# Powers of a state-space kernel: turns as float and rounding, against turns as fixed-point int32 and a shift

## The chip, the cores and the metric

One core of one Trainium2 chip. The metric is device time in microseconds (us), the median of the runs shown. Lower is better.

## What is computed

`x` is 32 sequences of 64 heads by 1024 positions. Two residual steps follow each other:

```python
# step 1, per head h with N = 64 modes: a long convolution
dtA = (-exp(log_A_real) + 1j * A_imag) * exp(log_dt)[:, None]
Ct  = (C_re + 1j * C_im) * (exp(dtA) - 1) / A
K   = 2 * einsum('hn,hnl->hl', Ct, exp(dtA[:, :, None] * arange(1024))).real
x   = x + (causal_conv(x, K) + x * D[:, None]) * (arange(1024) < length)
# step 2, per sequence b: a linear layer with a low-rank part of its own
x   = x + x @ W.T + bias + 2.0 * (x @ A[slot[b]].T) @ B[slot[b]]
```

The change concerns the complex exponential. For a mode with angle theta and a position j, the kernel needs cos and sin of theta * j. [...]

## The kernel before, in words

Positions are cut into ND = 8 blocks of Q = 128. The 64 heads are worked in eight sets of G = 8 heads. For each set q the kernel makes `pows`, 128 partitions (64 modes twice: cosine in the lower half, sine in the upper) by 8 heads by 129 positions: the magnitude times the sine of the turns. From it come a transform `psV` (L431) that is copied to `vin`, the injection of x into block states `psU` (L445), copied to `st`, the first block of the convolution kernel (`make_k`, L459), and later the outputs (L523). Sets 0 and 1 (16 heads) go another way: their whole kernel is formed by `make_k_direct` (L473), stored to DRAM, read back as shifted windows (512 KB a head), and convolved by `direct` (L488). After all sets, a loop over 16 tiles does the linear layer on TensorE (L582 to L602).

The engines run programs of their own, and their order is written out by hand; an instruction waits on counting semaphores, and everything behind it on its engine waits as well.

- **The turns of a set** are made in the order GEN = 2, 0, 3, 4, 5, 1, 6, 7 in three buffers `turn[0..2]` that go round, so the turns of the fourth set and later wait for the powers of three sets before. ScalarE writes them, one instruction a head (`turns`, L618): position times `freq` plus an offset of 0.25 or 0.5.
- **Whole turns** are dropped in two operations. For sets 2, 0, 3 and 4 VectorE rounds into `pows` (`whole`, L868: add and subtract 1.5 * 2^23) and subtracts (`fraction`, L873). For sets 5, 1, 6 and 7 ScalarE adds the rounding constant (`rounded`, L630) and VectorE subtracts (`fraction_of_rounded`, L879).
- **Sine, magnitude, powers:** ScalarE takes the sine in place (`sines`, L635). VectorE writes the magnitude into `pows` (`magnitude`, L886, behind the fraction, as the rounded numbers lie there) and multiplies by the sine (`powers`, L894). `rotation` (L901) spreads coefficients for the transform.
- **Scans:** VectorE runs three scans over block states, two sets each (2 and 3, then 4 and 5, then 6 and 7), L934 to L942. The operations of later sets stand between their steps (`beside_a`, `beside_b`). A scan waits for the copies of u of both its sets (`copy_u`, L654).
- **TensorE** starts with WARM = 22 filler matmuls (L531) as soon as VectorE has written the arguments of `modes` (L981), then comes the transform of set 2, its injection, the direct k of set 0, WARM_GAP = 8 fillers (L536), then the transform of set 3, which waits for the powers of set 3 and for the row of k of set 0 to be copied. Outputs wait for the copy of y of two steps before (`take_y`, L690).
- **ScalarE's order** up to the first scan stands in L704 to L734. The copies of k rows (`k_rows`, L667, L669) release SyncE's store of a kernel to DRAM and the windows (L309, L318), and TensorE's next transform (`krow_ready`).
- **SyncE** issues loads and stores in one order; the windows 0 to 3 follow the store of set 0's rows. **GpSimd** makes nine small products (L1231 to L1235) as soon as `freq_ready` is 2; VectorE waits for three of them at L1009.

```python
            pe.wait_ge(lam_args, 1)
            for _ in range(WARM):
                pe.matmul(psV[:, 0, 0:256], cst[:, C_EYE:C_EYE + P], cst[:, 0:256], start=True, stop=True)
            make_v(2, 0)
            inject(2)
            make_k_direct(0, 2)
            for _ in range(WARM_GAP):
                pe.matmul(psY[:, 1, 0:256], cst[:, C_EYE:C_EYE + P], cst[:, 0:256], start=True, stop=True)
            make_v(3, 1)
```

Of the kernel before, what the change touches and what calls it, by code (L numbers as in the profile page):

```python
# [36 lines left out]
G = 8  # L37
# [5 lines left out]
WARM = 22  # L43
WARM_GAP = 8
PI = 3.141592653589793
TWO_PI = 6.2831850
ROUND = 12582912.0
LOG2E = 1.4426950408889634
# [5 lines left out]
C_J, C_EYE, C_M2, C_OFF, C_OFFX, C_LPOS, C_EXP, C_BM, C_SEL, C_FIRST, C_ROUND, C_END = (  # L54
    0, 129, 257, 321, 322, 323, 331, 355, 483, 485, 486, 487)


def constants():
# [7 lines left out]
    c[:, C_OFF] = np.where(p < N, 0.25, 0.5)  # L66
# [6 lines left out]
    c[:, C_ROUND] = ROUND  # L73
# [6 lines left out]
def conv_then_lora(nc, xT, xB, par, dvec, lens, slots, wT, bias2, loraA, loraB, consts, out):  # L80
# [5 lines left out]
    with ExitStack() as ctx:  # L86
# [16 lines left out]
        turn1 = sb("turn1", [P, G, Q], stack=early)  # L103
# [14 lines left out]
        turn2 = sb("turn2", [P, G, Q], stack=before)  # L118
# [22 lines left out]
        turn0 = sb("turn0", [P, G, Q], stack=one)  # L141
# [16 lines left out]
        turn = [turn0, turn1, turn2]  # L158
        zero = sa[0:2 * G, 0:4, :].rearrange("p a b -> p (a b)")
# [47 lines left out]
        whole_ready = sem("whole_ready")  # L207
# [71 lines left out]
        BY_ACT = (5, 1, 6, 7)  # L279
# [332 lines left out]
        def _(act):  # L612
            def turns(q, part=range(G)):

                if gen_at[q] > 2:
                    act.wait_ge(pows_ready, gen_at[q] - 2)
                for c in part:
                    a = act.activation(turn[gen_at[q] % 3][:, c, :], cst[:, C_J + 1:C_J + NJ], ACT.Identity,  # L618
                                       bias=cst[:, C_OFF:C_OFF + 1], scale=freq[:, q * G + c:q * G + c + 1])
                if c == G - 1:  # L620
                    a.then_inc(turn_ready, 1)

            def rounded(q):

                act.wait_ge(turn_ready, gen_at[q] + 1)
                if q in (1, 6):
                    act.wait_ge(k_made, k_at[0 if q == 1 else 1] + 1)
                if q == 7:
                    act.wait_ge(y_ready, y_done(2))
                act.activation(pows[PB[q]][:, :, 1:NJ], turn[gen_at[q] % 3][:], ACT.Identity,  # L630
                               bias=cst[:, C_ROUND:C_ROUND + 1]).then_inc(whole_ready, 1)
# [76 lines left out]
            act.wait_ge(freq_ready, 2)  # L708
# [25 lines left out]
            turns(5, range(4, G))  # L734
            rounded(5)
# [6 lines left out]
            rounded(1)  # L742
# [10 lines left out]
            rounded(6)  # L753
# [5 lines left out]
            rounded(7)  # L759
# [89 lines left out]
        def _(dve):  # L849
# [15 lines left out]
            def whole(q):  # L865

                dve.wait_ge(turn_ready, gen_at[q] + 1)
                dve.tensor_scalar(pows[PB[q]][:, :, 1:NJ], turn[gen_at[q] % 3][:], ROUND, -ROUND, ALU.add,  # L868
                                  ALU.add).then_inc(whole_ready, 1)

            def fraction(q):
                dve.wait_ge(whole_ready, gen_at[q] + 1)
                dve.tensor_tensor(turn[gen_at[q] % 3][:], turn[gen_at[q] % 3][:], pows[PB[q]][:, :, 1:NJ],  # L873
                                  ALU.subtract).then_inc(frac_ready, 1)

            def fraction_of_rounded(q):

                dve.wait_ge(whole_ready, gen_at[q] + 1)
                dve.scalar_tensor_tensor(turn[gen_at[q] % 3][:], pows[PB[q]][:, :, 1:NJ], -ROUND,  # L879
                                         turn[gen_at[q] % 3][:], ALU.add, ALU.subtract).then_inc(frac_ready, 1)  # L880
# [10 lines left out]
            def powers(q):  # L891
                dve.wait_ge(sin_ready, gen_at[q] + 1)
                dve.wait_ge(mag_ready, gen_at[q] + 1)
                dve.tensor_tensor(pows[PB[q]][:, :, 1:NJ], pows[PB[q]][:, :, 1:NJ], turn[gen_at[q] % 3][:],  # L894
                                  ALU.mult).then_inc(pows_ready, 1)
# [80 lines left out]
            dve.wait_ge(freq_ready, 2)  # L976
# [77 lines left out]
            whole(0)  # L1054
# [8 lines left out]
            dve.tensor_scalar(d_dir[:], d_sb[:, 0:ND_DIR, :], cst[:, C_FIRST:C_FIRST + 1], None,  # L1063
                              ALU.mult).then_inc(d_dir_ready, 1)
# [17 lines left out]
            def beside_a(d, after):  # L1082
                if (d, after) == (2, 0):
                    fraction_of_rounded(5)
# [6 lines left out]
                if (d, after) == (4, 1):  # L1091
                    fraction_of_rounded(1)
# [5 lines left out]
            def beside_b(d, after):  # L1098
                if (d, after) == (1, 1):
                    fraction_of_rounded(6)  # L1100
# [5 lines left out]
                if (d, after) == (3, 0):  # L1106
                    fraction_of_rounded(7)
# [109 lines left out]
        def _(pool):  # L1217
# [10 lines left out]
            pool.wait_ge(freq_ready, 2)  # L1228
# [48 lines left out]
```

## Time and profile before

| | |
|---|---|
| median of 3 runs | 348.24 us (347.62 to 348.36) |
| the profiled execution, its own time | 349.14 us |
| its span in the trace | 347.3 us |
| mean granted clock of TensorE | 0.994 of full speed |
| busy: TensorE, VectorE, ScalarE | 327.1, 271.6, 135.2 us |
| L618, turns on ScalarE, 64 instructions | 25.6 us |
| L868 and L873, rounding and subtracting on VectorE, 4 each | 2.7 and 4.9 us |
| L630 and L879, rounding on ScalarE, subtracting on VectorE, 4 each | 4.6 and 4.9 us |
| L531 and L536, filler matmuls, 44 and 16 records | 11.6 and 3.7 us |
| chain that ended last, shares of the span | TensorE 69%, VectorE 21%, ScalarE 5% |

Times of the trace count from the start of the span. A float32 matmul leaves two records. In a timeline, the figure in brackets is the idle time of the engine before the instruction, and what ended it. In the chain of waits each piece was released by the one above it. The busy time of one instruction includes its latency; instructions of one engine that don't wait for each other overlap by about 0.1 us, so what one costs in a queue is the distance of two starts.

### The profile page before, as it was taken

Reading aid. Unit: us, or ns where it says so; the run is one execution under the profiler, and the core shown is the slowest. Engines: PE = TensorE matmul, PEld = TensorE weight load, DVE = VectorE, ACT = ScalarE, POOL = GpSimd, SP = SyncE. Lnnn points to the kernel's source line nnn. Section 1 sums busy time; section 2 is a strip of 40 time slices with the busy share of each in tenths; the row PEclk is TensorE's granted clock in tenths of the full one; section 3 lists DMA queues with packets and bytes.
Section 4 is the critical chain, followed back from the end, with each engine's and each line's share of the span. In section 5 each row is a group of like instructions: output and inputs, shape, how many; then the busy total and the mean of one; then the engine's idle time right before and its main releaser. Section 6 shows DMA issues by size and latency. Waiting matters only on the chain.

```text
span 347.3 us, 5515 instructions
## 1 busy us (share of the span) xinstructions
PE 327.1 (94%) x1884; PEld 272.8 (79%) x1884; DVE 271.6 (78%) x440; ACT 135.2 (39%) x241; POOL 5.2 (1%) x18
## 2 busy tenths in 40 slices
PE   0698999999999989799999999999999999999996
PEld 0597998989999979677777787787787778778774
DVE  6999898989999989597786696687678669669620
ACT  5979758975433357322202211211220221121111
POOL 0500000000000000000000000000000000000000
PEclk9999999999999999899999999999999999999999
DMA  7901987029736345024134233233322423322011
GB/s 232 414 12 48 324 241 245 0 71 369 294 122 235 132 126 172 5 91 143 70 99 142 76 106 121 86 117 100 109 107 86 150 76 106 121 91 103 19 60 60
DMA packets 23596, 45.83 MB, mean 132 GB/s; under 512 B 2764, under 2 KB 13468, under 8 KB 22174
## 3 DMA queue, kind: packets, MB, share of 16 engines
q1 hardware_dynamic: 23362, 45.37, 38.7%
q10 hardware_dynamic: 220, 0.28, 0.2%
q8 instruction: 8, 0.13, 0.2%
q14 instruction: 6, 0.05, 0.0%
HBM read 37.15 MB, written 8.50 MB: 131 GB/s over the span
## 4 chain that ended last, share of the span: by engine, by line
PE 69%; DVE 21%; ACT 5%; issue 3%; DMA 1%; ACTq 0%; DVEq 0%
PE psU L594 18%; PE psU L582 18%; PE psU L598 17%; PE psV L531 3%; DVE st L939 3%; DVE sx L937 3%; DVE sa L934 3%; ACT turn L618 3%; PE psY L588 3%; DVE st L942 3%; DVE sx L936 2%; PE psU L602 2%; PE psU L445 2%; PE psV L431 1%; PE psY L518 1%
## 5 line engine op out<-in xcount | busy, mean ns | idle before, releaser
L816 ACT ACTIVATE res<-psU 128x512 f32<-128x512 f32 x32 | 19.1, 598 | 139.9 <-PE psU L602 139.9
L582 PE MATMUL psU<-w_hi,xs_hi 128*128 128x512 f32 x256 | 64.0, 402 | 2.0 <-ACT xs_hi L834 2.0
L598 PE MATMUL psU<-w_lo,xs_hi 128*128 128x512 f32 x256 | 64.8, 395 | 0.0
L594 PE MATMUL psU<-w_hi,xs_lo 128*128 128x512 f32 x256 | 64.0, 402 | 0.0
L582 PEld LDWEIGHTS psU<-w_hi,xs_hi 128*128 128x128 f32 x256 | 49.1, 192 | 14.2 <-issue 2.3
L594 PEld LDWEIGHTS psU<-w_hi,xs_lo 128*128 128x128 f32 x256 | 46.9, 188 | 13.3 <-issue 3.2
L598 PEld LDWEIGHTS psU<-w_lo,xs_hi 128*128 128x128 f32 x256 | 48.2, 188 | 11.5
L1186 DVE COPY h_sum<-psY 32x128 f32<-32x128 f32 x16 | 4.5, 279 | 45.1 <-PE psY L588 45.1
L488 PE MATMUL psY<-x,window 128*128 128x256 f32 (+7 forms) x256 | 37.7, 307 | 0.0
L488 PEld LDWEIGHTS psY<-x,window 128*128 128x128 f32 x256 | 36.4, 191 | 1.6 <-issue 0.8
L1155 DVE TENSOR_TENSOR zt<-x,mask 128x1024 f32 (+1 forms) x15 | 29.9, 1996 | 0.5
L518 PE MATMUL psY<-x,toep 128*128 128x256 f32 x80 | 24.2, 384 | 2.1 <-ACT x L690 2.1
L618 ACT ACTIVATE turn<-cst,freq 128x128 f32<-128x128 f32 x64 | 25.6, 483 | 1.2 <-ACT krow L669 1.2
L690 ACT ACTIVATE x<-psY 128x512 f32<-128x512 f32 x28 | 16.5, 594 | 22.3 <-PE psY L488 13.2
L803 ACT ACTIVATE xs_hi<-xt 128x1024 fp32r<-128x1024 f32 x15 | 15.9, 1060 | 22.0 <-DVE xt L1158 22.0
L531 PE MATMUL psV<-cst 128*128 128x256 f32 x44 | 11.6, 432 | 11.4 <-DVE modes L981 11.4
L523 PE MATMUL psY<-st,pows 128*128 128x224 f32 x80 | 21.7, 352 | 0.0
L1165 DVE TENSOR_TENSOR xs_lo<-xt,xs_hi 128x1024 fp32r<-128x1024 f32 x16 | 19.6, 1226 | 1.4 <-ACT xs_hi L834 0.4
L1177 DVE TENSOR_TENSOR b_stk<-b_raw,b_stk 32x1024 fp32r<-32x1024 f32 x16 | 19.5, 1217 | 0.6
L531 PEld LDWEIGHTS psV<-cst 128*128 128x128 f32 x44 | 9.7, 222 | 13.0 <-issue 11.3
L1158 DVE TENSOR_TENSOR xt<-xt,zt 128x1024 f32<-128x1024 f32 x15 | 18.4, 1225 | 1.6
L445 PE MATMUL psU<-x,vin 128*128 128x224 f32 x96 | 19.5, 357 | 0.0
(140 smaller groups left out, 394.4 us busy)
## 6 DMA issues: line engine op xcount, KB each, us to landing
x<-xT SPq DMA_DIRECT2D x8, 1024.0 KB, 9.6
window<-kdir SPq DMA_DIRECT2D x16, 512.0 KB, 5.1
xt<-xB SPq DMA_DIRECT2D x16, 512.0 KB, 3.3
out<-res SPq DMA_DIRECT2D x32, 256.0 KB, 2.0
toep<-kpad SPq DMA_DIRECT2D x6, 512.0 KB, 6.9
w_raw<-wT SPq DMA_DIRECT2D x1, 2048.0 KB, 16.4
w_raw<-wT SPq DMA_DIRECT2D x2, 1024.0 KB, 4.7
a_raw<-loraA SPq DMA_DIRECT2D x32, 64.0 KB, 1.8
```

Of the source, the lines that this page charges most:

```text
L445: mm = pe.matmul(psU[:, c, 0:(ND - 1) * B], vin[:, c, :], x[:, q * G + c, 0:(ND - 1) * B], start=True, stop=True)
L488: mm = pe.matmul(psY[:, at % 2, k * 256 + lag * B:(k + 1) * 256], window[:, i % 4, lag * Q:lag * Q + Q], x[:, i, 0:(ND - lag) * B], start= ...
L518: pe.matmul(psY[:, at % 2, k * 256:(k + 1) * 256], toep[g % 2][:, c, :], x[:, g * G + c, :], start=True, stop=False)
L523: mm = pe.matmul(psY[:, at % 2, k * 256 + B:(k + 1) * 256], pows[PB[g]][:, c, 1:NJ], states(g)[:, c, :, :].rearrange("p d b -> p (d b)"), ...
L531: pe.matmul(psV[:, 0, 0:256], cst[:, C_EYE:C_EYE + P], cst[:, 0:256], start=True, stop=True)
L582: pe.matmul(acc[:, cols], xs_hi[u][:, c, :], w_hi[:, c, cols], start=(c == 0), stop=False)
L594: pe.matmul(acc[:, cols], xs_lo[u][:, c, :], w_hi[:, c, cols], start=False, stop=False)
L598: pe.matmul(acc[:, cols], xs_hi[u][:, c, :], w_lo[:, c, cols], start=False, stop=False)
L618: a = act.activation(turn[gen_at[q] % 3][:, c, :], cst[:, C_J + 1:C_J + NJ], ACT.Identity, bias=cst[:, C_OFF:C_OFF + 1], scale=freq[:, q * ...
L1155: dve.tensor_tensor(zt[:], z, m, ALU.mult).then_inc(z_masked, 1)
L1165: dve.tensor_tensor(xs_lo[u][:].rearrange("p d f -> p (d f)"), xt[u][:].rearrange("p d b h -> p (d b h)"), xs_hi[u][:].rearrange("p d f -> ...
L1177: dve.tensor_tensor(b_stk[u][64:96, :], b_raw[u][:], b_stk[u][0:32, :].bitcast(F32), ALU.subtract).then_inc(b_ready, 1)
```

## The change

Turns are written by ScalarE as int32 in units of 2^-24 turn, with the sign reversed. The rate of a mode, made by two more small operations on VectorE and one more that replaces `freq` in the turns, is reduced to its fraction of a turn first, so that 128 times it fits in an int32. One VectorE operation shifts left by 8 bits in place: whole turns leave at the top, and what is left is the fraction in units of 2^-32 turn, as a signed number. The sine reads int32 and scales it to radians; its output is float in the same buffer. The eight roundings and the eight subtractions go; eight shifts come. The magnitude no longer waits for the fraction. The fillers go from 22 and 8 to 18 and 3. ScalarE's order is changed up to the first scan, and set 5's turns are no longer written in two parts; VectorE's order is changed in the same stretch. `freq_ready` is waited for at 3 in place of 2, on ScalarE, VectorE and GpSimd.

```diff
-WARM = 22
-WARM_GAP = 8
+WARM = 18
+WARM_GAP = 3
+TURN = 16777216.0
+WRAP = 8
+TURNS_TO_RADIANS = -6.2831850 / 4294967296.0
...
-    c[:, C_OFF] = np.where(p < N, 0.25, 0.5)
+    c[:, C_OFF] = np.where(p < N, -0.25, -0.5) * TURN
...
+        rate = tmp[:, 19 * H:20 * H]
...
                     a = act.activation(turn[gen_at[q] % 3][:, c, :], cst[:, C_J + 1:C_J + NJ], ACT.Identity,
-                                       bias=cst[:, C_OFF:C_OFF + 1], scale=freq[:, q * G + c:q * G + c + 1])
+                                       bias=cst[:, C_OFF:C_OFF + 1], scale=rate[:, q * G + c:q * G + c + 1])
...
-            def rounded(q):
...
             def sines(q):
                 act.wait_ge(frac_ready, gen_at[q] + 1)
-                act.activation(turn[gen_at[q] % 3][:], turn[gen_at[q] % 3][:], ACT.Sin,
-                               scale=-TWO_PI if q in BY_ACT else TWO_PI).then_inc(sin_ready, 1)
+                act.activation(turn[gen_at[q] % 3][:].bitcast(F32), turn[gen_at[q] % 3][:], ACT.Sin,
+                               scale=TURNS_TO_RADIANS).then_inc(sin_ready, 1)
...
-            act.wait_ge(freq_ready, 2)
+            act.wait_ge(freq_ready, 3)
             turns(2)
...
-            turns(3)
+            turns(3, range(0, 4))
+            sines(0)
             copy_v(2)
-            sines(0)
-            turns(4)
+            turns(3, range(4, G))
+            turns(4, range(0, 2))
+            sines(3)
+            turns(4, range(2, 6))
             k_rows(0)
-            sines(3)
             copy_u(2)
-            turns(5, range(0, 4))
+            turns(4, range(6, G))
             copy_v(3)
             sines(4)
             copy_u(3)
             k_rows(2)
             k_rows(3)
-            turns(5, range(4, G))
-            rounded(5)
+            turns(5)
...
             turns(1)
-            rounded(1)
             k_rows(4)
...
             k_rows(1)
-            rounded(6)
             take_y(2, 0)
...
             take_y(2, 3)
-            rounded(7)
             take_y(3, 0)
...
-            def whole(q):
-            def fraction(q):
-            def fraction_of_rounded(q):
+            def wrap(q):
+                dve.wait_ge(turn_ready, gen_at[q] + 1)
+                t = turn[gen_at[q] % 3][:]
+                dve.tensor_scalar(t, t, WRAP, None, ALU.logical_shift_left).then_inc(frac_ready, 1)
 
             def magnitude(q):
                 dve.wait_ge(modes_ready, 1)
-                dve.wait_ge(frac_ready, gen_at[q] + 1)
+                if q in (1, 6):
+                    dve.wait_ge(k_made, k_at[0 if q == 1 else 1] + 1)
+                if q == 7:
+                    dve.wait_ge(y_ready, y_done(2))
...
+            mark(dve.tensor_scalar(col(20), theta, TURN / (2 * PI), None, ALU.mult))
+            raw = mark(dve.tensor_scalar(col(21), theta, TURN / (2 * PI), ROUND * TURN, ALU.mult, ALU.add))
             dve.tensor_scalar(freq[:], theta, 1.0 / (2 * PI), None, ALU.mult).then_inc(freq_ready, 1)
+            dve.wait_ge(dve_step, raw)
+            dve.scalar_tensor_tensor(rate, col(21), -ROUND * TURN, col(20), ALU.add, ALU.subtract).then_inc(freq_ready, 1)
             dve.tensor_scalar(are, ea, -1.0, None, ALU.mult).then_inc(freq_ready, 1)
...
-            whole(2)
             lag1 = mark(dve.tensor_scalar(lag_turn[:, 1, :], lag_turn[:, 0, :], -ROUND, None, ALU.add))
-            fraction(2)
+            wrap(2)
...
             powers(2)
-            whole(0)
+            wrap(0)
...
-            fraction(0)
...
             powers(0)
-            whole(3)
-            fraction(3)
+            wrap(3)
+            magnitude(3)
             rotation(3)
-            magnitude(3)
             powers(3)
-            whole(4)
-            fraction(4)
+            magnitude(4)
             rotation(4)
-            magnitude(4)
+            wrap(4)
             powers(4)
```

Between the steps of the first two scans `wrap(5)`, `wrap(1)`, `wrap(6)` and `wrap(7)` take the places of `fraction_of_rounded`. The small product `d_dir` on VectorE moves up ahead of the lag products of set 0.

## Rows read from the trace of the kernel before

**Rows 1.** The page, busy us (share of the span) xinstructions:
```profile
PE 327.1 (94%) x1884; PEld 272.8 (79%) x1884; DVE 271.6 (78%) x440; ACT 135.2 (39%) x241; POOL 5.2 (1%) x18
```

**Rows 2.** The chain of waits, 11 to 40 us (start us, us, what):
```profile
11.37 11.65 PE psV L531 x44
23.02 1.78 PE psV L431 x16
24.80 3.15 PE psU L445 x16
...
28.52 3.65 PE psY L536 x16
...
33.20 2.02 PE psV L431 x16
...
39.41 0.69 DVE sa L934
```

**Rows 3.** Groups of instructions by form (| busy us, mean ns | idle before, releaser):
```profile
L618 ACT ACTIVATE turn<-cst,freq 128x128 f32<-128x128 f32 x64 | 25.6, 483 | 1.2 <-ACT krow L669 1.2
...
L635 ACT ACTIVATE turn<-turn 128x1024 f32<-128x1024 f32 x8 | 8.4, 1052 | 2.5 <-DVE turn L879 2.5
...
L873 DVE TENSOR_TENSOR turn<-turn,pows 128x1024 f32<-128x1024 f32 x4 | 4.9, 1220 | 0.1
...
L630 ACT ACTIVATE pows<-turn,cst 128x1024 f32<-128x1024 f32 x4 | 4.6, 1148 | 0.1
...
L868 DVE TENSOR_SCALAR pows<-turn 128x1024 f32<-128x1024 f32 x4 | 2.7, 685 | 0.0
...
L964 DVE TENSOR_SCALAR tmp<-tmp 128x128 int32<-128x128 f32 x1 | 0.2, 226 | 0.0
```

**Rows 4.** TensorE's timeline, 59 to 144 us (start us, us, ... [idle before <-releaser]):
```profile
59.48 2.02 PE L431 MATMUL psV<-rot,pows 128*128 128x128 f32 x16 [0.64 <-ACT krow L669]
...
74.13 0.70 PE L518 MATMUL psY<-x,toep 128*128 128x256 f32 x2 [0.55 <-ACT x L690]
...
128.25 0.70 PE L518 MATMUL psY<-x,toep 128*128 128x256 f32 x2 [1.51 <-ACT x L690]
...
143.45 5.54 PE L582 MATMUL psU<-w_hi,xs_hi 128*128 128x512 f32 x16 [1.97 <-ACT xs_hi L834]
```

**Rows 5.** VectorE's timeline, 8 to 127 us:
```profile
8.13 0.20 DVE L973 TENSOR_SCALAR freq<-tmp 128x64 f32<-128x64 f32 x1
8.24 0.19 DVE L974 TENSOR_SCALAR tmp<-tmp 128x64 f32<-128x64 f32 x1
...
21.19 1.22 DVE L894 TENSOR_TENSOR pows<-pows,turn 128x1024 f32<-128x1024 f32 x1
...
26.41 1.23 DVE L894 TENSOR_TENSOR pows<-pows,turn 128x1024 f32<-128x1024 f32 x1
...
58.79 1.22 DVE L879 SCALAR_TENSOR_TENSOR turn<-pows,turn 128x1024 f32<-128x1024 f32 x1 [0.93 <-ACT pows L630]
...
100.77 0.69 DVE L934 TENSOR_TENSOR sa<-st,lam_own 128x512 f32<-128x512 f32 x1
...
125.34 1.22 DVE L1129 TENSOR_TENSOR b_stk<-scratch 2x1024 fp32r<-2x1024 f32 x1
```

**Rows 6.** ScalarE's timeline, 24 to 101 us:
```profile
24.84 0.60 ACT L644 ACTIVATE vin<-psV 128x512 f32<-128x512 f32 x1 [0.29 <-PE psV L431]
...
29.35 0.36 ACT L667 ACTIVATE krow<-psV 128x254 f32<-128x254 f32 x1
...
99.25 0.92 ACT L654 ACTIVATE st<-psU 128x896 f32<-128x896 f32 x1 [0.60 <-PE psU L445]
```

**Rows 7.** Tile window, issues of 32.4 to 33.0 us, and their landing:
```profile
L318 SPq DMA_DIRECT2D window<-kdir x2: 343/388/434, 32.4 to 32.8; - x2
...
DMA to landing us min/median/max: 3.9/4.8/5.7
```

**Rows 8.** Windows of 1 us (us, PE busy, granted clock, DMA share, GB/s):
```profile
145.00:146.00 1.00, 1.00 (x4) 0.50 0.00 0
```

More of the change, by code:

```diff
@@ L53 @@
 MA, MB = 8, 16
-C_J, C_EYE, C_M2, C_OFF, C_OFFX, C_LPOS, C_EXP, C_BM, C_SEL, C_FIRST, C_ROUND, C_END = (
-    0, 129, 257, 321, 322, 323, 331, 355, 483, 485, 486, 487)
+C_J, C_EYE, C_M2, C_OFF, C_OFFX, C_LPOS, C_EXP, C_BM, C_SEL, C_FIRST, C_END = (
+    0, 129, 257, 321, 322, 323, 331, 355, 483, 485, 486)
 def constants():
@@ L72, in constants @@
     c[:, C_FIRST] = p % 32 == 0
-    c[:, C_ROUND] = ROUND
     c[3 * 32, C_SEL] = 1.0
@@ L102, in conv_then_lora @@
         vin = sb("vin", [P, G, P], stack=early)
-        turn1 = sb("turn1", [P, G, Q], stack=early)
+        turn1 = sb("turn1", [P, G, Q], I32, stack=early)
         coef_lag = sb("coef_lag", [P, HD + 3, ND], stack=early)
@@ L117, in conv_then_lora @@
         lag_turn = sb("lag_turn", [P, 3, HD], stack=before)
-        turn2 = sb("turn2", [P, G, Q], stack=before)
+        turn2 = sb("turn2", [P, G, Q], I32, stack=before)
         before.close()
@@ L140, in conv_then_lora @@
         one = ExitStack()
-        turn0 = sb("turn0", [P, G, Q], stack=one)
+        turn0 = sb("turn0", [P, G, Q], I32, stack=one)
         pows = [None] * NPB
@@ L206, in conv_then_lora @@
         turn_ready = sem("turn_ready")
-        whole_ready = sem("whole_ready")
         frac_ready = sem("frac_ready")
@@ L278, in conv_then_lora @@
         split_at = {g: n for n, g in enumerate((2, 3, 0, 1, 4, 5, 6, 7))}
-        BY_ACT = (5, 1, 6, 7)
         CG = 4
@@ L893, in powers @@
                 dve.wait_ge(mag_ready, gen_at[q] + 1)
-                dve.tensor_tensor(pows[PB[q]][:, :, 1:NJ], pows[PB[q]][:, :, 1:NJ], turn[gen_at[q] % 3][:],
-                                  ALU.mult).then_inc(pows_ready, 1)
+                dve.tensor_tensor(pows[PB[q]][:, :, 1:NJ], pows[PB[q]][:, :, 1:NJ],
+                                  turn[gen_at[q] % 3][:].bitcast(F32), ALU.mult).then_inc(pows_ready, 1)
             def rotation(q):
@@ L972, in _ @@
             dve.wait_ge(rates_ready, 2)
+            mark(dve.tensor_scalar(col(20), theta, TURN / (2 * PI), None, ALU.mult))
+            raw = mark(dve.tensor_scalar(col(21), theta, TURN / (2 * PI), ROUND * TURN, ALU.mult, ALU.add))
             dve.tensor_scalar(freq[:], theta, 1.0 / (2 * PI), None, ALU.mult).then_inc(freq_ready, 1)
+            dve.wait_ge(dve_step, raw)
+            dve.scalar_tensor_tensor(rate, col(21), -ROUND * TURN, col(20), ALU.add, ALU.subtract).then_inc(freq_ready, 1)
             dve.tensor_scalar(are, ea, -1.0, None, ALU.mult).then_inc(freq_ready, 1)
             dve.wait_ge(in_small, 64)
-            dve.wait_ge(freq_ready, 2)
+            dve.wait_ge(freq_ready, 3)
             mark(dve.tensor_scalar(args[:, 0:H], freq[:], float(Q), 0.25, ALU.mult, ALU.add))
@@ L1057, in _ @@
                                             lag_mag[:].unsqueeze(1).to_broadcast([P, 2, HD, ND]), ALU.mult))
-            fraction(0)
+            dve.tensor_scalar(d_dir[:], d_sb[:, 0:ND_DIR, :], cst[:, C_FIRST:C_FIRST + 1], None,
+                              ALU.mult).then_inc(d_dir_ready, 1)
             dve.wait_ge(dve_step, scaled)
@@ L1062, in _ @@
                                                coef[:, 0:HD, a].unsqueeze(2).to_broadcast([P, HD, ND]), ALU.mult))
-            dve.tensor_scalar(d_dir[:], d_sb[:, 0:ND_DIR, :], cst[:, C_FIRST:C_FIRST + 1], None,
-                              ALU.mult).then_inc(d_dir_ready, 1)
             magnitude(0)
@@ L1083, in beside_a @@
                 if (d, after) == (2, 0):
-                    fraction_of_rounded(5)
+                    wrap(5)
                 if (d, after) == (2, 1):
@@ L1091, in beside_a @@
                 if (d, after) == (4, 1):
-                    fraction_of_rounded(1)
+                    wrap(1)
                 if (d, after) == (5, 0):
@@ L1099, in beside_b @@
                 if (d, after) == (1, 1):
-                    fraction_of_rounded(6)
+                    wrap(6)
                 if (d, after) == (2, 0):
@@ L1106, in beside_b @@
                 if (d, after) == (3, 0):
-                    fraction_of_rounded(7)
+                    wrap(7)
                     rotation(7)
@@ L1227, in _ @@
             are, aim, cr, ci = col(6), prm[:, 2, :], prm[:, 3, :], prm[:, 4, :]
-            pool.wait_ge(freq_ready, 2)
+            pool.wait_ge(freq_ready, 3)
             for o, a, b in ((22, are, are), (23, aim, aim), (24, cr, are), (25, ci, aim),
```

15 lines of the change are left out of this document (removed).

## The prediction

> **What bounds the kernel now.** The page's busy table comes first: TensorE is busy for 327.1 of 347.3 us [rows 1], so a gain must shorten TensorE's own work, or an idle time of it. The chain of waits shows where TensorE can be late at all. Up to the first scan it runs through filler matmuls (L531, L536), the first transforms and the injection, and hands over at 39.41 to VectorE's scan [rows 2]. The timeline of TensorE gives its idle times behind that: 0.64 us at 59.48 (a row of k is awaited), 0.55 at 74.13 (a copy of y), 1.51 at 128.25 (again a copy of y) and 1.97 at 143.45 [rows 4]. In the loop of the second half no row of turns or sines occurs, so it only starts earlier or later. The question is how much earlier TensorE and the scans get through 0 to 128 us.
>
> The profiled execution took 349.14 us with a span of 347.3; the median is 348.24. All sums are differences inside this execution and are taken off the median.
>
> **Unit costs.** Rounding a set of turns costs VectorE 0.685 us (L868), subtracting it 1.22 (L873 and its like); one behind another without a wait they take about 0.60 and 1.14, so 1.74 for a set. ScalarE's rounding (L630, four sets) costs 1.15. A turn on ScalarE is 25.6/64 = 0.40, so 3.2 for a set; a sine 1.05 [rows 3]. A filler matmul is 3.65/8 = 0.456 at full clock (two records each) [rows 2].
>
> The shift has no row. Nearest are L868, also one source and one destination of 128x1024 four-byte numbers in SBUF, at 0.685, and L964, which writes int32: its 0.226 for 128 elements and L868's 0.685 for 1024 are 0.51 ns an element apart, about half of L873's price; the far end is 1.22, as for an operation on two tensors [rows 3]. I take 0.69 (0.60 in a queue): of the two it shares form and width with L868. The ends stay in the range. The Trainium skill, VectorE: DVE Perf Modes, section "What auto-detection actually checks", lets one source and destination in SBUF with an even outer dimension run two results a cycle, and asks for no float; by that the sum below is minus 4.0, without the mode minus 1.6. For ScalarE's int32 output and input I take no extra cost; the row nearest is L964 again, though it is another engine's.
>
> **Start.** Two instructions go ahead of the frequency and one behind it, which waits. The small ones follow each other by 0.11 us, as L973 and L974 do from 8.13 [rows 5], so everything that waits for freq_ready, ScalarE's turns and GpSimd's products too, comes about 0.37 later. VectorE's products of modes, which start the fillers, as well: 11.37 becomes 11.74 [rows 2]. Then VectorE saves 1.74 - 0.60 = 1.14 at set 2, net 0.77. The powers of set 2 start at 20.42 instead of 21.19 and end at 21.64 [rows 5]. GpSimd's last product, late by 0.37, is needed 0.77 earlier; I take the cost as 0.1 at most.
>
> **Fillers.** Four of 22 go from the warm-up: 4 x 0.456 = 1.82. The warm-up of 11.65 us [rows 2] ends at 11.74 + 9.83 = 21.57 rather than 23.02. The first transform then waits for the powers and starts at 21.74: minus 1.28.
>
> **ScalarE's new order.** Shift 0 runs behind the powers of set 2 and is done at 22.23. ScalarE, with four of set 3's turns already written, stands idle for about a microsecond and does sine 0 until 23.2. Only then come the copies of v for set 2: the second starts at 23.7 instead of 24.84 [rows 6], the first ends at 23.8. So the injection starts at 23.95 (before: 24.80 [rows 2]), which hands 0.4 of the gain back. It ends at 27.10, the direct k at 27.67, and three fillers instead of eight (minus 2.28) at 29.04.
>
> VectorE meanwhile: the powers of set 0 started at 26.41 [rows 5], now 0.77 + 1.14 earlier, 24.5, and end their turn at 25.7. The other turns of set 3 are written from 24.2 to 25.8, so shift 3 runs at 25.9 to 26.55, magnitude and rotation (1.14 each) to 28.83, and the powers of set 3 are done at 30.05. Sine 3 (26.65 to 27.65) is covered by the magnitude; without that cover it would cost 1. The second transform started at 33.20 [rows 2] and now starts at 30.15: minus 3.05. It also waits for the row of k 0, which ScalarE reads behind sine 3 and four turns of set 4, from 29.24 to 29.90: no reserve there. Before, that read began at 29.35 [rows 6]: it is not earlier, and neither is the DMA chain behind it, SP's store and the four windows issued from 32.45 on. The first lands 3.9 us and the second 5.7 us after its issue, at 36.35 and 38.5 [rows 7]. TensorE will want them at about 37.0, behind two products for k, and 39.3. They are hidden with 0.65 left.
>
> Behind the read, ScalarE copies two halves of u (1.6) and writes the last two turns of set 4 until 32.23. Only then can it copy v for set 3, whose transform is over at 32.17: the injection starts at 32.9 and ends at 36.02 instead of 38.34. The first scan begins at 37.1 instead of 39.41 [rows 2]: **minus 2.3**, on TensorE and VectorE alike. A check by TensorE's account: 4.1 of fillers less, 0.37 later start, 1.4 more idle.
>
> **Behind the first scan** all three engines carry the 2.3, and four roundings of ScalarE and two thirds of a microsecond (0.54) per fraction go. Rounding 1 no longer stands ahead of k row 4: the idle 0.64 goes. Rounding 6 no longer stands ahead of the first copy of y for group 2: the 0.55 at 74.13 goes too [rows 4]. Scan 0 ends 1.6 earlier on top (0.54 twice, and most of the 0.93 that it waited for rounding 1 [rows 5], less what the turns themselves still take), so it stays ahead of TensorE. Scan 1 waits for the copies of u of set 5, behind set 7's turns on ScalarE: 0.8 earlier. With two shifts for two fractions it ends 1.9 earlier. Scan 2 started at 100.77 behind it, while its input was ready at 100.17 [rows 5, 6]; now the input, 1.2 earlier with TensorE, is the later one: scan 2 starts 1.7 earlier. Behind its end stand the bias row at 125.34, ScalarE's first split of the weights and the copy of y for which TensorE waits at 128.25 [rows 4, 5]. So that restart comes 1.7 earlier: part of the idle 1.51 goes. From there nothing differs. **Sum: 2.3 + 1.7 = 4.0.**
>
> **Rivals.**
> 1. The shift runs at 1.22. Powers 2 move by 0.23 only, each link of the chain 2, 0, 3 gets 0.54 longer, the first scan gains 0.8, scan 1 keeps only its earlier start: minus 1.6, 346.6. For: no row of a shift. Against: L868's form. 0.12.
> 2. The clock falls where the fillers were. TensorE idles 1.1 us from 29.04 and 0.7 from 32.2. Before, an idle 1.97 was followed by a granted clock of 0.50 (1.2 instead of 2.4 GHz) in the slices from 145 to 148 [rows 4, 8], which cost about 1.7 us; the idle 1.51 at 126.7 and the 1.02 ahead of 33.20 were not followed by one. So 346.0. The Trainium skill, TensorE: Matmul & The Clock Gate, Part 1, says that the throttled state is the default and that activity lifts it, which speaks against removing nine fillers; the trace agrees at 145. 0.10. Together with the first rival it gives 348.3: no change, 0.03. The fall at 145 may also stay out: 342.5, 0.05.
> 3. The later gains are handed back: a copy of y or u on ScalarE, or a window, is late by the half microsecond that stands between it and TensorE in four places. Then about 2.3 remain: 345.9. 0.08.
> 4. Slower: ScalarE converts to and from int32 at half speed. From L618 to L635, 128 to 1024 elements, a doubling would add some 0.1 to a turn and 0.85 to a sine: 32 turns and four sines ahead of the first scan are 6.6 us more on an engine that has 1.1 idle there, against 2.3 of gain, and some 2 more before scan 1: about 353. It decides from half of that price on, the later gains left aside. Against it: L964 writes int32 at no surcharge. 0.05.
>
> **Numbers.** My forecast, 348.24 - 4.0 = 344.2, has 0.57. The range 342.8 to 346.8 takes in the first three rivals and leaves out the combination, the clock that stays up and rival 4 (0.13), beside misses of the main case. Faster by over 0.2% (about what a measurement of this kernel can tell from none: its three runs span 0.2%): 0.92; same 0.03; slower 0.05.
>
> **What would show it.** L868, L873, L879 and L630 gone, eight shifts of 0.69; 36 records of L531's kind and 6 of L536's; first transform near 21.7, second near 30.2, first scan near 37.1; no idle ahead of set 5's transform and in group 2's outputs; scan 2 near 96.8; TensorE's loop near 139.5 instead of 143.45. Wrong would be shifts of 1.2, int32 sines over 1.1, a granted clock below 1 between 28 and 40, or a wait of the direct matmuls for a window.

## The result, and the profile after

The changed kernel takes 345.33 us (median of 5 runs, 343.49 to 345.76) against 348.36 (median of 5, 347.62 to 349.03) for the kernel before: ratio 0.9903, 95% interval 0.9875 to 0.9931. The forecast was 344.2 in a range of 342.8 to 346.8. So it is faster by 3.0 us where 4.0 were forecast. (An angle is counted in turns, that is divided by 2 pi; both kernels give the sine only the fraction that is left when whole turns are dropped.) The profiled execution is the fastest of the runs, 343.49 with a span of 341.7.

The page, busy times and the shares of the chain that ended last:

```profile
PE 321.3 (94%) x1866; PEld 267.8 (78%) x1866; DVE 265.1 (78%) x439; ACT 130.9 (38%) x237; POOL 4.7 (1%) x18
...
PE 81%; DVE 13%; ACT 2%; issue 1%; DMA 1%; DVEq 0%; ACTq 0%
```

TensorE is still the bound, with 5.8 us less than in [rows 1]. Of the chain VectorE now holds 13% instead of 21%. The groups that replace those of [rows 3]:

```profile
L619 ACT ACTIVATE turn<-cst,tmp 128x128 int32<-128x128 f32 x64 | 25.6, 482 | 1.5 <-ACT krow L660 1.2 <-DVE tmp L959 0.3
...
L626 ACT ACTIVATE turn<-turn 128x1024 f32<-128x1024 int32 x8 | 8.4, 1055 | 1.9 <-DVE turn L858 1.9
...
L858 DVE TENSOR_SCALAR turn<-turn 128x1024 int32<-128x1024 int32 x8 | 5.6, 705 | 0.7 <-ACT turn L619 0.7
```

All eight shifts are there. Seen one by one, they take 0.69 except the first, 0.81 beside GpSimd's products; so the shift costs what L868 cost. Turns written as int32 take 482 ns (before 483), sines that read int32 1055 ns (before 1052): the conversions cost nothing that can be seen. This trace agrees with what the prediction cited from the Trainium skill, VectorE: DVE Perf Modes, section "What auto-detection actually checks": the int32 shift takes 0.69 us, and not the 1.22 of an operation on two tensors.

The chain of waits between 20 and 42 us, which answers to [rows 2]:

```profile
20.47 1.22 DVE pows L875
21.69 0.61 DVE turn L858
22.32 1.06 ACT turn L626
23.38 1.06 ACT vin L635 x2
24.45 1.54 ACT turn L619 x4
26.01 0.69 DVE turn L858
...
28.89 1.23 DVE pows L875
30.21 2.02 PE psV L432 x16
32.23 0.62 issue
32.85 3.27 PE psU L446 x16
...
37.13 4.71 PE psY L489 x32
```

The reader sees the path that was worked out ahead: powers of set 2, shift 0, sine 0, two copies of v, four turns, shift 3, powers of set 3 at 28.89 and the second transform at 30.21 (forecast 30.15). Then the injection starts 0.62 behind the transform's end (forecast 0.7). The chain calls it issue; in ScalarE's timeline the two copies of v run from 32.16 to 33.24, so it is the copy of v that the injection waits for. The windows are there when TensorE wants them at 37.13.

TensorE's timeline, the first pieces and the rows that answer to [rows 4]:

```profile
11.78 9.40 PE L532 MATMUL psV<-cst 128*128 128x256 f32 x36 [11.78 <-DVE modes L966]
21.79 2.02 PE L432 MATMUL psV<-rot,pows 128*128 128x128 f32 x16 [0.61 <-issue]
24.01 3.27 PE L446 MATMUL psU<-x,vin 128*128 128x224 f32 x16 [0.20 <-ACT vin L635]
...
124.15 0.70 PE L519 MATMUL psY<-x,toep 128*128 128x256 f32 x2 [1.26 <-ACT x L681]
...
139.35 4.00 PE L583 MATMUL psU<-w_hi,xs_hi 128*128 128x512 f32 x16 [1.97 <-ACT xs_hi L823]
```

The idle times of 0.64 and 0.55 are gone, the one ahead of the weights' split is 1.26 instead of 1.51, and the loop starts at 139.35 instead of 143.45: 4.1 us earlier. VectorE's timeline:

```profile
37.20 0.69 DVE L915 TENSOR_TENSOR sa<-st,lam_own 128x512 f32<-128x512 f32 x1 [1.76 <-ACT st L645]
...
55.40 0.69 DVE L858 TENSOR_SCALAR turn<-turn 128x1024 int32<-128x1024 int32 x1 [0.28 <-ACT turn L619]
...
96.35 0.69 DVE L915 TENSOR_TENSOR sa<-st,lam_own 128x512 f32<-128x512 f32 x1
```

The first scan starts 2.2 earlier, the third 4.4 earlier than in [rows 5]; the third now starts when its input is copied, not when the second is through. The shift of set 1 at 55.40 waits 0.28 for the turns, where the subtraction of [rows 5] waited 0.93 for ScalarE's rounding. And the granted clock in slices of the loop (us, PE busy, granted clock, DMA share, GB/s):

```profile
141.00:142.00 1.00, 1.00 (x6) 1.00 0.06 16
...
145.00:146.00 1.00, 1.00 (x6) 1.00 0.47 125
```

It stays at 1.00 where [rows 8] show 0.50, and L583's first 16 records take 4.00 us instead of 5.54. So between the two traces there are 4.1 us of schedule and 1.5 of clock, 5.6 in all, while the medians are 3.0 apart. That gap was what the experiments had to explain.

### The profile page after: what moved, and what is told of

Its sections match the earlier page's. It is cut to its first block, busy times and chain, and to the rows that moved or that the text cites. A ratio compares the mean times of both kernels' runs of the same rounds, so it can differ in the third digit from the quotient of the medians.

```text
span 341.7 us, 5465 instructions
## 1 busy us (share of the span) xinstructions
PE 321.3 (94%) x1866; PEld 267.8 (78%) x1866; DVE 265.1 (78%) x439; ACT 130.9 (38%) x237; POOL 4.7 (1%) x18
## 4 chain that ended last, share of the span: by engine, by line
PE 81%; DVE 13%; ACT 2%; issue 1%; DMA 1%; DVEq 0%; ACTq 0%
PE psU L595 18%; PE psU L583 18%; PE psU L599 17%; PE psY L489 7%; PE psU L446 5%; PE psY L519 3%; PE psV L432 3%; PE psY L589 3%; PE psY L524 3%; PE psU L603 2%; DVE st L920 1%; DVE sx L918 1%; DVE sa L915 1%; DVE sx L917 1%; DVE st L923 1%
## 5 line engine op out<-in xcount | busy, mean ns | idle before, releaser
L583 PE MATMUL psU<-w_hi,xs_hi 128*128 128x512 f32 x256 | 62.5, 395 | 2.0 <-ACT xs_hi L823 2.0
L583 PEld LDWEIGHTS psU<-w_hi,xs_hi 128*128 128x128 f32 x256 | 47.9, 187 | 13.8 <-issue 2.3
L619 ACT ACTIVATE turn<-cst,tmp 128x128 int32<-128x128 f32 x64 | 25.6, 482 | 1.5 <-ACT krow L660 1.2
L532 PE MATMUL psV<-cst 128*128 128x256 f32 x36 | 9.4, 427 | 11.8 <-DVE modes L966 11.8
L446 PEld LDWEIGHTS psU<-x,vin 128*128 128x128 f32 x96 | 17.8, 190 | 1.1 <-issue 1.1
```

The source lines that it names most:

```text
L446: mm = pe.matmul(psU[:, c, 0:(ND - 1) * B], vin[:, c, :], x[:, q * G + c, 0:(ND - 1) * B], start=True, stop=True)
L583: pe.matmul(acc[:, cols], xs_hi[u][:, c, :], w_hi[:, c, cols], start=(c == 0), stop=False)
```

## The experiments

**Is it the clock?** Each run lists its mean granted clock. The stretch at half clock from about 145 to 148.4 takes 0.005 off it in the kernel before's own trace (0.994). A mean of 0.998 or 0.999 need not be such a fall: in a_oldorder_f's trace (0.998) the clock is at 1.00 until 342 and falls to 0.50 only behind the last matmul, which ends at 340.4. In the first comparison four of the five runs of the changed kernel have 0.995 (344.97 to 345.76), and one has 1.000 (343.49). The edit, on either kernel:

```diff
             last_states(7)
+            pe.wait_ge(krow_ready, 3 * NG)
+            for _ in range(4):
+                pe.matmul(psV[:, 0, 0:256], cst[:, C_EYE:C_EYE + P], cst[:, 0:256], start=True, stop=True)
```

> The kernel before, with four filler matmuls (1.8 us at full clock) in TensorE's idle 1.97 us ahead of the loop of the second half. Open: the two traces differ by 4.1 us at the start of that loop, the medians by 3.0. Theory 1, the fall of the clock behind that idle time costs a different amount in different runs and blurs the comparison: the granted clock stays at 1.00 from 140 to 150 us, this kernel comes about 1.5 us below the kernel before (346.8), and against the changed kernel with the same fillers the difference is 4.1. Rival, something else in the first half varies from run to run: the clock may stay up, but the two filled kernels are still 3.0 apart. Second rival, the fillers delay the loop: no gain, and the loop starts later than 143.45 us.

> The changed kernel with four filler matmuls in the same idle time ahead of the loop. Theory 1 (the clock's fall is what most of its runs pay and its profiled run did not): 342.7 to 343.5, the time of the run whose clock did not fall, in every round, 1.5 to 2 us below the changed kernel and 4.1 below the filled kernel before. Rival (the spread comes from elsewhere): 345, as without the fillers.

Measured: the filled kernel before 347.66 (12 runs), the filled changed kernel 343.55 (4 runs), 4.1 apart. TensorE's timeline, the first transform and the loop's start, of the filled kernel before:

```profile
23.69 1.95 PE L431 MATMUL psV<-rot,pows 128*128 128x128 f32 x16
...
142.15 1.89 PE L571 MATMUL psV<-cst 128*128 128x256 f32 x8
144.29 4.00 PE L585 MATMUL psU<-w_hi,xs_hi 128*128 128x512 f32 x16 [0.25 <-ACT xs_hi L837]
```

Of the filled changed kernel:

```profile
137.14 1.89 PE L572 MATMUL psV<-cst 128*128 128x256 f32 x8
139.28 4.00 PE L586 MATMUL psU<-w_hi,xs_hi 128*128 128x512 f32 x16 [0.25 <-ACT xs_hi L826]
```

The fillers (L571, L572) lie in the idle time and 0.25 of it is left. So they delay nothing, and the clock is 0.999 or 1.000 in every run. The loop of the filled kernel before does start 0.84 later than in [rows 4], but that comes from the start of the kernel: its first transform starts at 23.69 instead of 22.85, because the clock rose later (11 of the 44 filler records take over 500 ns, 9 in the trace of the kernel before; they take 379 once the clock is up). The two filled traces are thus 5.0 apart at the loop and not 4.1: the profiled run of the filled kernel before is one of its slowest (348.43), and the changed kernel hides a rise as late as 16.4 behind the powers of set 2 (first transform at 21.79 in a_fill). But the expected 1.5 us below the kernel before did not come: it is 0.65 (ratio 0.9981, interval 0.9970 to 0.9991), because in this set only 4 of 24 runs of the kernel before had the fall (348.91 to 349.22, against 347.63 to 348.65 of the rest). So theory 1 holds in its core, with a correction: the fall does not come in the same share of runs of each kernel. In the first comparison most runs of the changed kernel fell behind the same idle 1.97 us.

The changed kernel again, beside its filled form, on another chip:

> The filled changed kernel once more, beside the changed kernel itself on the same chip: 343.5 to 344.5 with the granted clock at 1.00 in every run. My theory: 1.0 to 1.8 below the changed kernel, which pays for the fall in most runs. Rival: within 0.5 of it.

> The changed kernel once more, for its spread: two groups of runs, one near 343.5 to 344.4 with a granted clock of 1.00, a larger one 1.5 to 1.8 above it at 0.995, and nothing between that a late rise of the clock at the start (0.8) does not explain. Rival: one group around 345, whatever the clock.

Measured: the changed kernel 343.56, five runs between 343.21 and 343.64 and one at 345.66 with a clock of 0.995; ratio to before 0.9862 (0.9838 to 0.9886). The medians are 5.3 apart, and the ratio says 4.8. Filled 344.15 (343.71 to 344.18). Two groups, as expected, but this time one run in six had the fall, so the fillers had nothing to win and the expectation for a_fill_2 missed. One fall costs the changed kernel about 2 us; how often it comes changes from set to set.

```text
runs by mean granted clock (us)             1.000 to 0.998          0.995 to 0.993
changed kernel, first comparison            343.49                  344.97 to 345.76 (4)
changed kernel, second                      343.21 to 343.64 (5)    345.66
before, beside b_fill                       347.63 to 348.65 (20)   348.91 to 349.22 (4)
before, beside after_2                      347.65 to 348.86 (6)    349.00 to 349.25 (5)
before, beside a_oldorder_f                 347.72 to 348.75 (10)   348.95 to 349.31 (7)
```

The spans of the runs say more. From the loop's start to the end of the span it is 202.3 us in all traces without a fall there and 203.9 in the three with one (before, b_few, a_twice), so the fall itself costs 1.55. Taken off the span of each run, this gives an estimate of when its loop began. In the kernel before, the 16 runs with a fall began it at 143.2 to 143.6 and the 36 others at 143.5 to 144.7, some 0.7 later in the middle. In the changed kernel it leans the other way: 139.3 to 140.0 with a fall, 139.1 to 139.5 without. That is why the two groups of the kernel before lie only 0.9 apart and those of the changed kernel about 2.

**Do the fillers of the change gain by themselves?** On the kernel before:

```diff
-WARM = 22
-WARM_GAP = 8
+WARM = 18
+WARM_GAP = 3
```

> The kernel before with the fewer fillers of the change alone (18 and 3). My theory (the powers of set 3 set the second transform, not the fillers): the transform still starts at 33.2, TensorE idles some 3.3 us ahead of it, and nothing is gained. If so long an idle time lets the clock fall as the 1.97 us at 141.5 did, the granted clock shows 0.50 for some 3 us between 32 and 40 and the kernel is 1 to 2 us slower than before, 349.5 to 350; if not, it stays at 348.4. Rival (the fillers themselves stood in the way): 1 to 2 us faster.

Measured: 350.07 (348.82 to 350.63, 7 runs), ratio 1.0047 (1.0031 to 1.0063), slower. TensorE's timeline:

```profile
32.89 2.02 PE L431 MATMUL psV<-rot,pows 128*128 128x128 f32 x16 [3.30 <-DVE pows L894]
```

The transform starts at 32.9, where the powers of set 3 let it, after 3.3 us of idle time: 0.3 is gained. In this trace the clock does not fall there; its one fall is at the loop (0.50 in the slices from 144 to 147). Two of the seven runs have one fall (0.995, 348.8), five have two (0.99, 350.0 to 350.6), and the second costs 1.2 to 1.8. In which place those five fell the second time no trace of them shows; the next kernel has a trace with a fall ahead of the second transform.

**The order of ScalarE and VectorE without int32.** The filled kernel before with the fewer fillers and this order on ScalarE (on VectorE the magnitude of set 3 ahead of its rotation and the rotation of set 4 ahead of its rounding, float operations kept):

```diff
-            turns(3)
+            turns(3, range(0, 4))
+            sines(0)
             copy_v(2)
-            sines(0)
-            turns(4)
+            turns(3, range(4, G))
+            turns(4, range(0, 2))
+            sines(3)
+            turns(4, range(2, 6))
             k_rows(0)
-            sines(3)
...
```

> The filled kernel before (float turns, two operations a set, 347.66) with the new order of ScalarE and VectorE up to the first scan and the fewer fillers: the change without its int32. My theory (the new order pays only when the fraction of set 0 is early): sine 0 waits until 24.5 with the copies of v behind it, the injection of set 3 ends some 1.3 us later than before, the first scan near 40.7, the time 348.5 to 349.5, and where the clock falls in the idle time ahead of the second transform over 350. Rival (the order alone brings a part of the gain): below 347.

Measured: 349.53 (348.74 to 349.91, 12 runs), ratio 1.0022 (1.0009 to 1.0035). Order and fewer fillers without int32 cost time. Six runs at a clock of 0.998 or more lie at 348.7 to 349.3, where the filled kernel before had 347.3 to 348.5; six at 0.995 lie at 349.8 to 349.9. As the fewer fillers alone moved the second transform 0.3 earlier in b_few's trace, the loss of the first six is put down to the order; the order with the fillers of before was not run. Its trace is one of the latter:

```profile
26.44 3.27 PE L445 MATMUL psU<-x,vin 128*128 128x224 f32 x16 [1.67 <-ACT vin L647]
...
34.01 3.57 PE L431 MATMUL psV<-rot,pows 128*128 128x128 f32 x16 [2.23 <-DVE pows L899]
```

Granted clock (us; busy of PE, PEld, DVE, ACT, POOL; granted clock, DMA share, GB/s):

```profile
33.00:34.00 1.00, 0.00 (x0) 0.03 (x1) 1.00 (x2) 1.00 (x4) 0.00 (x0) 0.92 0.00 0
34.00:35.00 1.00, 0.99 (x5) 1.00 (x6) 1.00 (x1) 1.00 (x3) 0.00 (x0) 0.50 0.08 16
36.00:37.00 1.00, 1.00 (x7) 1.00 (x6) 0.97 (x2) 0.60 (x1) 0.00 (x0) 0.50 0.19 29
```

The injection of set 2 waits 1.67 us for the copy of v, which stands behind sine 0, and sine 0 waits for the float fraction. Behind an idle 2.23 us ahead of the second transform the granted clock drops to 0.50 (1.2 GHz) from about 33.9 to 37.3, and that transform takes 3.57 instead of 2.02. The Trainium skill, TensorE: Matmul & The Clock Gate, Part 1, has the throttled state as the default that activity lifts. The trace agrees here, with 0.50 behind an idle 2.23 us and 1.00 again from 37.3 with TensorE busy; b_few's 3.30 us without a fall shows that an idle time does not bring it every time. The first scan starts at 41.7, later than the 40.7 expected by that fall.

**The old order with int32.** The reverse of the ScalarE diff above, on the filled changed kernel, VectorE's order kept:

> The filled changed kernel with ScalarE's order of before up to the first scan. My theory: sine 0 then waits for the copies of v of set 2, the powers of set 3 come near 30.9 and the copy of v for set 3 0.6 us later; the first scan near 37.8 in place of 37.2, the time 344.0 to 344.4. Rival (the order is worth most of the gain): 345.5 or more. Second rival (worth nothing): 343.6.

Measured: 344.91 (344.32 to 345.66, 6 runs), ratio to before 0.9891; the filled changed kernel had 0.9863 and 0.9869 in two sets. So the order is worth about 0.9 us, where 0.6 was expected; the intervals of the ratios (0.9870 to 0.9911 here, 0.9845 to 0.9880 and 0.9849 to 0.9889 there) do not tell the two apart. TensorE's timeline:

```profile
22.80 1.95 PE L432 MATMUL psV<-rot,pows 128*128 128x128 f32 x16
...
32.28 2.02 PE L432 MATMUL psV<-rot,pows 128*128 128x128 f32 x16 [2.31 <-DVE pows L876]
```

The second transform waits 2.31 us for the powers, and two of the six runs show a fall (0.994 and 0.995, 345.66 and 345.45). The first transform began late, at 22.80, as the clock rose only at 18.0: in the old order sine 0 stands behind the copies of v of set 2, so a late transform is passed on to the powers. Beside a trace with an equally late rise and the new order (a_round_f, below: first transform 22.69, first scan 38.02) the first scan is 1.0 later, at 38.99.

**The fillers of before with int32**, WARM = 22 and WARM_GAP = 8 on the filled changed kernel:

> The changed kernel, with the four fillers ahead of the loop that hold its clock, and with the 22 and 8 fillers of before in place of 18 and 3. To be compared with the filled changed kernel (343.55). My theory (with int32 the powers come early, and the old fillers would now be what TensorE waits behind): the first transform at 23.0, the second near 32.3 in place of 30.2, the injection behind it 1.3 later, the time 344.9 to 345.3. Rival (the fillers lie in idle time): 343.6.

Measured: 345.75 (344.84 to 346.18, 6 runs), ratio 0.9912, so 1.5 to 1.7 slower than with the fewer. TensorE's timeline:

```profile
11.74 12.72 PE L532 MATMUL psV<-cst 128*128 128x256 f32 x44 [11.74 <-DVE modes L969]
24.30 1.95 PE L432 MATMUL psV<-rot,pows 128*128 128x128 f32 x16
...
33.46 1.95 PE L432 MATMUL psV<-rot,pows 128*128 128x128 f32 x16
```

No idle time is left ahead of either transform: the fillers are the bound. Both transforms are 1.1 to 1.3 later than expected. The reason is the rise of the clock at the start: 14 of the 44 records take over 500 ns, 9 in the trace of the kernel before, from which the times were expected. The fillers between 16 and 17 us, here (duration ns min/median/max):

```profile
L532 PE MATMUL psV<-cst x4: 631/631/631, 15.7 to 17.0; 128*128 128x256 f32 x4
```

In the changed kernel's trace:

```profile
L532 PE MATMUL psV<-cst x6: 379/379/379, 15.8 to 16.9; 128*128 128x256 f32 x6
```

631 ns is the slow level, 379 the fast one; the starts are 0.43 and 0.22 us apart. Here the change from one to the other comes near 17.8 us, there near 14.6. The granted clock column of the windows reads 1.00 in both, so at the start of these traces the records' durations must be read. The same 36 records thus took between 9.4 and 11.0 us in the traces.

**The price of the shift.** On the changed kernel:

```diff
-                dve.tensor_scalar(t, t, WRAP, None, ALU.logical_shift_left).then_inc(frac_ready, 1)
+                half = mark(dve.tensor_scalar(t, t, WRAP // 2, None, ALU.logical_shift_left))
+                dve.wait_ge(dve_step, half)
+                dve.tensor_scalar(t, t, WRAP // 2, None, ALU.logical_shift_left).then_inc(frac_ready, 1)
```

> The changed kernel with each shift by 8 done as two shifts by 4, so that the dropping of whole turns costs about 1.3 us a set in place of 0.6. It prices the prediction's first rival. My theory (the path to the first scan runs through the shifts of sets 2, 0 and 3): the first scan starts 1.5 to 2.0 us later, at 38.7 to 39.2, and the time is 1.5 to 2.5 us above the changed kernel, 347.0 to 347.8. Rival (the shifts are covered by ScalarE and TensorE): within 0.5 us of the changed kernel.

Measured: 349.83 (348.21 to 350.11, 12 runs), ratio 1.0029 (1.0013 to 1.0044): the whole gain is lost. TensorE's timeline:

```profile
32.40 2.02 PE L432 MATMUL psV<-rot,pows 128*128 128x128 f32 x16 [1.50 <-DVE pows L877]
...
127.72 0.70 PE L519 MATMUL psY<-x,toep 128*128 128x256 f32 x2 [2.01 <-ACT x L681]
...
142.92 5.53 PE L583 MATMUL psU<-w_hi,xs_hi 128*128 128x512 f32 x16 [1.97 <-ACT xs_hi L823]
```

Each second shift costs 0.73 with its wait. The second transform is 2.2 later, the first scan starts at 39.39, 2.2 later, and 1.4 more are lost in the scans: the loop starts 3.6 later. The five runs with one fall lie at 348.2 to 348.6, 3 us above the changed kernel's runs with one fall. The other seven have a second fall, 1.5 more; the idle time ahead of the second transform is 1.50 us here instead of 0.87. Where the second fall comes no trace shows, as the profiled run has one fall only, at the loop. The shifts are on the path, and the expected 1.5 to 2.5 was too little.

**The roundings of ScalarE behind the first scan.** Four dead operations of their size put back into the filled changed kernel:

```diff
+            def rounded(q):
+                act.wait_ge(turn_ready, gen_at[q] + 1)
...
+                act.activation(pows[PB[q]][:, :, 1:NJ], cst[:, C_J + 1:C_J + NJ].unsqueeze(1).to_broadcast([P, G, Q]),
+                               ACT.Identity, bias=cst[:, C_OFF:C_OFF + 1]).then_inc(whole_ready, 1)
...
             turns(1)
+            rounded(1)
             k_rows(4)
...
             k_rows(1)
+            rounded(6)
             take_y(2, 0)
```

They write values that the magnitude then overwrites; rounded(5) and rounded(7) stand in their old places too, and the magnitude waits for them.

> The filled changed kernel with the four roundings of ScalarE put back as dead work (1.15 us each into the buffer that the magnitude overwrites, with the waits of before), turns and shifts unchanged. It prices the prediction's terms of 0.64 and 0.55 behind the first scan. My theory: TensorE idles 0.6 ahead of set 5's transform and 0.5 in group 2's outputs again, and the time is 1.0 to 1.2 above 343.55. Rival (ScalarE has room): no difference, the 4.1 us lie all ahead of the first scan and in VectorE's shorter scans.

Measured: 345.29 (344.83 to 345.65, 6 runs), ratio 0.9899 against 0.9863 and 0.9869: 1.0 to 1.25, as expected. TensorE's timeline:

```profile
58.10 2.02 PE L433 MATMUL psV<-rot,pows 128*128 128x128 f32 x16 [0.64 <-ACT krow L673]
...
72.75 0.70 PE L520 MATMUL psY<-x,toep 128*128 128x256 f32 x2 [0.55 <-ACT x L694]
...
141.50 4.00 PE L587 MATMUL psU<-w_hi,xs_hi 128*128 128x512 f32 x16 [0.25 <-ACT xs_hi L840]
```

Both idle times of [rows 4] are back at their sizes. From the first scan (38.02 here, 37.40 in a_fill_2) to the loop it is 103.5 us here and 102.2 there: 1.3.

**A version that goes further.** VectorE has 1.76 us of idle time ahead of the first scan, and adds the bias row in 1.2 behind the last one, where TensorE waits for it at 124. The edit, on the filled changed kernel:

```diff
             powers(4)
+            dve.wait_ge(bias_step, 3)
+            dve.tensor_tensor(b_stk[0][ones_rows, :], bias_hi, bias_in, ALU.add).then_inc(bias_ready, 1)
...
             scan(2, beside_c)
-            dve.wait_ge(bias_step, 3)
-            dve.tensor_tensor(b_stk[0][ones_rows, :], bias_hi, bias_in, ALU.add).then_inc(bias_ready, 1)
```

> The filled changed kernel with the addition for the bias row (1.2 us on VectorE, behind the last scan) moved into VectorE's idle 1.76 us ahead of the first scan. My theory (the 1.25 us for which TensorE waits at 124 hang on that addition through ScalarE's first split of the weights): the wait at 124 goes, the time is 1.0 to 1.3 us below the filled changed kernel of the same call, about 342.4. Rival (TensorE waits for the end of the scan itself, or for the other splits): no more than 0.3.

> As a_bias, with 15 fillers ahead of the first transform in place of 18. My theory (in runs where the clock rises late the fillers end at 22.8 and not at 21.2, behind the powers of set 2, and push the first scan by 0.8): the median comes 0.3 to 0.8 below a_bias and the runs lie closer together. Rival (fewer fillers leave an idle time in which the clock falls, or it rises later): equal or up to 1.5 slower.

Measured: a_bias 342.39 (341.98 to 342.67), ratio 0.9815 (0.9798 to 0.9832), against 344.15 for the filled kernel on the same chip: 1.8 less, more than the 1.0 to 1.3 expected. The addition in VectorE's timeline:

```profile
36.15 1.22 DVE L1064 TENSOR_TENSOR b_stk<-scratch 2x1024 fp32r<-2x1024 f32 x1
```

The wait at 124 is gone, and TensorE's loop starts at 138.52, 100.6 us behind the first scan (102.2 in a_fill_2). a_warm, with WARM = 15: 342.16 (341.98 to 343.00), ratio 0.9817 (0.9798 to 0.9836), no difference from a_bias that can be told. TensorE's timeline:

```profile
11.96 8.58 PE L532 MATMUL psV<-cst 128*128 128x256 f32 x30 [11.96 <-DVE modes L969]
21.97 2.02 PE L432 MATMUL psV<-rot,pows 128*128 128x128 f32 x16 [1.43 <-issue]
```

The clock rises while the 30 records run and does not fall in the 1.43 us behind them. The expected 0.3 to 0.8 is not shown. The profiled run of a_bias did have a late rise (17.6; first transform at 22.55, loop at 138.52) and that of a_warm an early one (15.8; 21.97 and 138.03), but the times of the runs overlap.

## Where the prediction was right, and the step that missed

- **Unit costs.** Shift 0.69 as L868, int32 on ScalarE free: right. What the first rival and the fourth needed did not occur. (A fraction saves 0.54, about half a microsecond and not two thirds, as the text beside it has it; the sum uses 0.54.)
- **Start and fillers.** Powers of set 2 at 20.47 (forecast 20.42), first transform at 21.79 (21.74). The warm-up was 9.4 us where 9.8 was forecast; the forecast took the stretch at the slow level from one trace as fixed, and the 36 records vary by 1.6 us. The early rise of the profiled run helped the forecast: with one as late as in a_bias the first transform comes at 22.55.
- **ScalarE's order.** Second transform 30.21 (30.15), injection 32.85 (32.9), first scan 37.20 (37.1): right to a tenth, with the idle times of ScalarE where they were placed. a_oldorder_f puts the new order's worth at about 0.9, and in b_order_f, without int32 and with the fewer fillers, there is a loss.
- **Behind the first scan.** The 0.64 and 0.55 went, and a_round_f brought both back. The third scan came at 96.35 (96.8), but 0.3 of that lead was lost again up to TensorE's restart at 124.15; the loop at 139.35 (139.5). Sum in the trace 4.1, forecast 4.0.
- **Rival 1, the price of a slow shift.** It was put at 2.4 us for 0.54 more a set. a_twice, with 0.73 more a set, lost 3.6 of schedule, more than the 3.2 in proportion; the chain of three shifts and the scans were priced somewhat low.
- **Rival 2, the clock where the fillers were.** It did not occur in the changed kernel: idle times of 0.87 and 0.62 there. It is real: b_order_f's trace shows it behind 2.23 us, and the clocks of the runs speak for it in b_few and a_twice. Its price was read as 1.7; L582's first 16 records and the stretch behind the loop's start give 1.55.
- **The step that missed** is the conversion of the sum into a median. The sum was taken off the median of 348.24, whose three runs lie in the group without the fall at 145, while its terms come from the one execution that had it, at 349.14; and the fall's absence in the changed kernel got only 0.05. Taken off the execution it was read from, the sum gives 345.1, and the four runs of the changed kernel that had the fall took 345.0 to 345.8. It is a matter of each run: in the first comparison four of five runs of the changed kernel had the fall, in the second one of six. That makes the missing 1.0 us of the first median and the gain of 5.3 in the second. With the idle time filled on both sides the medians were 4.1 apart. So the schedule was forecast well, but how near the median came to 344.2, and from which side, was chance: the forecast lies between the two groups, and no run of the changed kernel took between 343.7 and 344.9.

## What to carry to other kernels

When a chain goes back and forth between two engines, count each link's position in both queues: here 1.1 us a set came off each of three links, and the new order could put sine 0 ahead of the copies without a loss only because the fraction had become early. Filler matmuls that keep the clock up are sized for the wait that they cover; when the wait shrinks they become the bound (1.5 us here), and when they are cut while the wait stays, the clock can fall (b_few, 1.8 us slower, by the clocks of its runs). Before a median is compared with a trace, sort the runs by their granted clock, since an idle time at the edge gives two groups whose shares change between sets of runs.

## What the hardware showed that was not expected

- Behind the same idle time of 1.97 us the clock fell in 4 of 5, then in 1 of 6 runs of one kernel; behind 3.30 us it did not fall in one trace. What decides it within a run is not settled here.
- The fall costs 1.55 us in every trace that has it at the loop, yet the groups of runs are 0.9 apart in the kernel before and about 2 in the changed kernel. By the estimates from the spans, the runs that fall reach the loop 0.7 earlier than the others in the one and 0.3 later in the other. So in the kernel before, the fall goes with the moment at which the idle time comes; in the changed kernel the groups overlap and the two comparisons ran on different chips. Why it falls is not shown.
- The rise came between 14.6 and 18.0 us in the traces, with fillers that all start within 0.8 us of each other, and the granted clock column does not show it.
